# Convolution taps as split products, with per-part gathers and a reordered opening

## The edit

The near taps and `kv` are split into fp32r parts. A convolution becomes three fp32r products with the near taps over both halves at once (288 columns) and one plain product of 144 columns with the far taps. ScalarE writes the high part of `kv` and VectorE the low part, in rings of four heads, in steps 12 to 15 and 0 to 2. The taps are no longer held in full: they are loaded per head into a ring of four, and the gather that builds the Toeplitz rows is one per part, four in all. Heads 0 and 9 of the last group and its six heads of the tail stay plain. In the order of the slots, heads 0 to 2 stand later by one place: (12, 3), (13, 1) and (14, 0) instead of (12, 2), (12, 3) and (13, 1). In the opening two warming products go, the first projections are ordered so that products with high parts come first and each kind waits for its own operand, and on VectorE one preparation of weights and one addition stand inside step 1, behind the row maxima, instead of ahead of step 0.

```diff
-    for h, at in enumerate([(12, 2), (12, 3), (13, 1), (14, 2), (14, 3), (15, 0), (15, 1), (15, 3)]):
+    for h, at in enumerate([(12, 3), (13, 1), (14, 0), (14, 2), (14, 3), (15, 0), (15, 1), (15, 3)]):
         OWN[at] = ("conv", h)
...
+    PLAIN = (0, 9)
+    RING = 4
+    SPLIT = {12: (0, 1, 2), 13: (3, 4), 14: (5, 6, 7), 15: (8, 9)}
+    SPLIT_LAST = {12: (1, 2), 13: (3, 4), 14: (5, 6, 7, 8)}
+    SPLIT_FORMER = {0: (10, 11), 1: (12, 13, 14), 2: (15,)}
...
-        toeplitz = sb("toeplitz", [CH, 2 * P])
+        taps = sb("taps", [RING, 3, P], FR)
+        kv_hi = sb("kv_hi", [RING, KC, NB * TRI], FR)
+        kv_lo = sb("kv_lo", [RING, KC, NB * TRI], FR)
...
+        late_taps = arena[:, 0:2 * P * (CH - LATE)].rearrange("p (n m l) -> p n m l", m=2, l=P)
...
             def toeplitz_part(n):
 
                 if n == 0:
-                    sp.wait_ge(pad_ready, 1)
+                    sp.wait_ge(pad_split, 1)
                     sp.dma_start(pad_dram[:, :], pad_sb[0:CH, :]).then_inc(pad_stored, 16)
-                elif n == 1:
-                    sp.wait_ge(pad_stored, 16)
-                    sp.dma_start(rows_dram[:, :, :].rearrange("l h m -> h l m"),
-                                 bass.AP(pad_dram, P, [[3 * P, CH], [-1, P], [1, 2 * P]])).then_inc(rows_stored, 16)
+                    sp.dma_start(split_dram[0], pad_hi[0:CH, :].bitcast(F32)).then_inc(pad_stored, 16)
+                    sp.dma_start(split_dram[1], pad_lo[0:CH, :].bitcast(F32)).then_inc(pad_stored, 16)
+                    return
+                part = n - 1
+                if part == 0:
+                    sp.wait_ge(pad_stored, 48)
+                if part < 2:
+                    src = bass.AP(split_dram, P + part * CH * 2 * P, [[2 * P, CH], [-1, P], [1, P]])
                 else:
-                    sp.wait_ge(rows_stored, 16)
-                    sp.dma_start(toeplitz[:, :, :], rows_dram[:, :, :]).then_inc(toeplitz_loaded, 16)
+                    src = bass.AP(pad_dram, (4 - part) * P, [[3 * P, CH], [-1, P], [1, P]])
+                sp.dma_start(rows_dram[:, :, part].rearrange("l h m -> h l m"), src).then_inc(rows_stored, 16)
+
+            def load_taps(g, convs):
+
+                for n in convs:
+                    if g * CH + n >= RING:
+                        former = (g, n - RING) if n >= RING else (g - 1, n - RING + CH)
+                        sp.wait_ge(x_written, conv_turn(*former))
+                    parts = slice(2, 4) if g == LAST and n in PLAIN else slice(0, 3)
+                    o = taps[:, n % RING, 0:parts.stop - parts.start]
+                    sp.dma_start(o.rearrange("p m l -> p (m l)").bitcast(F32),
+                                 rows_dram[:, n, parts].rearrange("p m l -> p (m l)")).then_inc(taps_loaded[n % RING], 16)
+
+            def load_late_taps(convs):
+
+                sp.dma_start(late_taps[:, convs[0] - LATE:convs[-1] - LATE + 1],
+                             rows_dram[:, convs[0]:convs[-1] + 1, 2:4]).then_inc(late_taps_loaded, 16)
...
-                    if kind == "first" and h in (4, 6, 8):
-                        toeplitz_part(h // 2 - 2)
+                    if kind == "first" and 6 <= h < 11:
+                        toeplitz_part(h - 6)
+                    if kind != "first":
+                        load_taps(g - 1, {2: (11, 12), 3: (13, 14), 4: (15,)}.get(h, ()))
+                    if h == (12 if kind == "first" else 7):
+                        after(sp, rows_stored, 64 if kind == "first" else 0)
+                        load_taps(g, (0, 1, 2, 3))
+                    if h == 7 and last:
+                        load_late_taps((10, 11, 12, 13))
+                    if h == 9 and last:
+                        sp.wait_ge(x_written, bank_turn(kind, g, ("ctx", 1)))
+                        load_late_taps((14, 15))
+                    if h == 15 and not last:
+                        load_taps(g, (4, 5, 6))
...
+                    load_pair(10)
+                    load_pair(11)
+                    load_pair(12)
+                    load_taps(g, (4, 5))
+                    load_pair(14)
+                    load_taps(g, (6, 7))
+                    load_pair(15)
                 if not last:
                     load_split(g + 1, 0)
+                    load_taps(g, (7, 8, 9))
                     load_split(g + 1, 1)
+                    load_taps(g, (10,))
...
+            def kv_high(g, n):
+
+                act.wait_ge(kv_ready, 4 * g + n // QH + 1)
+                if g * CH + n >= RING:
+                    former = (g, n - RING) if n >= RING else (g - 1, n - RING + CH)
+                    act.wait_ge(x_written, conv_turn(*former))
+                nc.scalar.activation(kv_hi[:, n % RING], kv[:, (n // QH) % 2, :, n % QH].rearrange("p c b t -> p c (b t)"),
+                                     ACT.Copy).then_inc(kv_hi_ready, 1)
+
+            def kv_highs(kind, g, t):
+
+                for of, n in splits(kind, g, t):
+                    kv_high(of, n)
...
                     read_bank(kind, g, (t, 2))
+                    kv_highs(kind, g, t)
                     if runs(kind, t - 1):
                         exps(g, t - 1)
...
+            def kv_low(g, n):
+
+                dve.wait_ge(kv_hi_ready, split_count(g, n))
+                nc.vector.tensor_tensor(kv_lo[:, n % RING], kv[:, (n // QH) % 2, :, n % QH].rearrange("p c b t -> p c (b t)"),
+                                        kv_hi[:, n % RING].bitcast(F32), ALU.subtract).then_inc(kv_lo_ready, 1)
...
+                    if t < 13:
+                        kv_lows(kind, g, t)
...
+                    if t >= 13:
+                        kv_lows(kind, g, t)
+                    if kind == "first" and t == 3:
+                        dve.wait_ge(pad_hi_ready, 1)
+                        nc.vector.tensor_tensor(pad_lo[0:CH, :], pad_sb[0:CH, 0:2 * P], pad_hi[0:CH, :].bitcast(F32),
+                                                ALU.subtract).then_inc(pad_split, 1)
                     if kind == "first":
+                        if t == 1:
+                            prep_low(1)
+                            dve.wait_ge(ssm_loaded, 32)
+                            dve.wait_ge(pad_zeroed, 1)
+                            nc.vector.tensor_tensor(pad_sb[0:CH, P:P + 1], pad_sb[0:CH, P:P + 1], skip_sb[0:CH, :],
+                                                    ALU.add).then_inc(pad_ready, 1)
...
             prep_low(0)
-            prep_low(1)
-            dve.wait_ge(ssm_loaded, 32)
-            dve.wait_ge(pad_zeroed, 1)
-            nc.vector.tensor_tensor(pad_sb[0:CH, P:P + 1], pad_sb[0:CH, P:P + 1], skip_sb[0:CH, :],
-                                    ALU.add).then_inc(pad_ready, 1)
             group("first", 0, False)
...
-                pe.wait_ge(w_ready, 1)
-                pe.wait_ge(xT_ready, 1)
                 t = slice(0, 2 * P)
+                pe.wait_ge(w_hi_ready, 1)
+                pe.wait_ge(xT_hi_ready, 1)
                 for m in range(2):
                     for c in range(KC):
-                        three(bank_qk[m][:, t], w_hi[:, 0, m, c], w_lo[:, 0, m, c], xT_hi[:, c, t], xT_lo[:, c, t],
-                              c == 0, False)
+                        nc.tensor.matmul(bank_qk[m][:, t], w_hi[:, 0, m, c], xT_hi[:, c, t], start=c == 0, stop=False)
+                pe.wait_ge(w_ready, 1)
+                for m in range(2):
+                    for c in range(KC):
+                        nc.tensor.matmul(bank_qk[m][:, t], w_lo[:, 0, m, c], xT_hi[:, c, t], start=False, stop=False)
+                pe.wait_ge(xT_ready, 1)
+                for m in range(2):
+                    for c in range(KC):
+                        nc.tensor.matmul(bank_qk[m][:, t], w_hi[:, 0, m, c], xT_lo[:, c, t], start=False, stop=False)
+
+            def project_second_half(m):
+
+                t = slice(2 * P, 4 * P)
+                if m == 0:
+                    pe.wait_ge(xT_hi_ready, 2)
+                for c in range(KC):
+                    nc.tensor.matmul(bank_qk[m][:, t], w_hi[:, 0, m, c], xT_hi[:, c, t], start=False, stop=False)
+                    nc.tensor.matmul(bank_qk[m][:, t], w_lo[:, 0, m, c], xT_hi[:, c, t], start=False, stop=False)
+                if m == 0:
+                    pe.wait_ge(xT_ready, 2)
+                for c in range(KC):
+                    last = nc.tensor.matmul(bank_qk[m][:, t], w_hi[:, 0, m, c], xT_lo[:, c, t], start=False,
+                                            stop=c == KC - 1)
+                last.then_inc(qk_done[m], 1)
...
-            def convolve(g, h, o=bank_x):
-
-                if h % QH == 0:
-                    pe.wait_ge(kv_ready, 4 * g + h // QH + 1)
+            def plain_conv(h, near, far, o):
+
                 src = kv[:, (h // QH) % 2, :, h % QH].rearrange("p c b t -> p c (b t)")
                 n = NB * TRI
-                near, far = toeplitz[:, h, 0:P], toeplitz[:, h, P:2 * P]
```

(71 more changed lines are left out.)

## The program it belongs to

```python
x = x + attn(layernorm(x), w_qkv, w_o)

# second part: k = v = ctx, q = layernorm(x); here B = 16, H = 16, head_dim = 8, L = 256
kv = jnp.einsum('bhil,bhjl->bijhl', k_, v_)
kv_f = jnp.fft.rfft(kv, n=fft_size)
kernel_f = jnp.fft.rfft(ssm_kernel, n=fft_size)
y = jnp.fft.irfft(kv_f * kernel_f, n=fft_size)[..., :L]
out = y + kv * D[None, None, None, :, None]
out = jnp.einsum('bijhl,bhil->bjhl', out, q_)
x = x + out

# third part
x = x + einsum('bsi,oi->bso', layernorm(x), binarised(weight)) + bias
```

## The kernel as it stood

| | us |
|---|---|
| time, median of 3 runs (lowest to highest) | 550.7 (550.42 to 550.74) |
| the profiled execution, its own time | 550.96 |
| its span in the profile | 549.2 |
| TensorE busy | 542.5 |
| VectorE busy | 386.6 |
| ScalarE busy | 331.6 |
| GpSimd busy | 133.3 |

### One profiled run, no edit

The page is one execution under the profiler, slowest core; times in us unless marked ns, Lnnn a source line. Parts: engine busy times, 40 slices in busy tenths (PEclk is TensorE's granted clock), DMA queues, the critical chain, the costliest instruction groups (busy, mean ns, idle before and its releaser), DMA issues.

```text
span 549.2 us, 9828 instructions
## 1 busy us (share of the span) xinstructions
PE 542.5 (99%) x3457; PEld 487.3 (89%) x3457; DVE 386.6 (70%) x722; ACT 331.6 (60%) x972; POOL 133.3 (24%) x199
## 2 busy tenths in 40 slices
PE   8999999999999999999999999999999999999997
PEld 6888888898888888889888888899988889999996
DVE  5688666664767888654486899764457788863787
ACT  3777666666656665556566665655665666555623
POOL 4543385242110003523020002612201000352201
PEclk9999999999999999999999999999999999999999
DMA  7999473213122232116112232123212214225001
GB/s 244 287 341 353 140 217 137 78 38 116 40 78 77 99 95 77 40 39 192 64 53 78 77 116 78 38 78 115 78 40 78 76 39 145 89 78 154 0 2 39
DMA packets 46562, 57.70 MB, mean 105 GB/s; under 512 B 3473, under 2 KB 31537, under 8 KB 46385
## 3 DMA queue, kind: packets, MB, share of 16 engines
q1 hardware_dynamic: 46512, 57.07, 32.0%
HBM read 46.55 MB, written 12.61 MB: 108 GB/s over the span
## 4 chain that ended last, share of the span: by engine, by line
PE 92%; DVE 4%; ACT 2%; issue 1%; DMA 1%; POOL 0%; DVEq 0%; ACTq 0%
PE bank_s L1175 10%; PE bank_q L1089 5%; PE bank_v L1089 5%; PE bank_q L1087 5%; PE bank_o L1087 5%; PE bank_o L1089 5%; PE bank_v L1087 5%; PE bank_q L1088 5%; PE bank_o L1088 5%; PE bank_v L1088 5%; PE bank_k L1087 5%; PE bank_k L1089 5%; PE bank_k L1088 5%; PE bank_x L1253 3%; PE bank_c L1184 3%; PE bank_c L1186 3%
## 5 line engine op out<-in xcount | busy, mean ns | idle before, releaser
L461 POOL TENSOR_TENSOR shared<-ctx_T 128x256 f32<-128x256 f32 (+7 forms) x128 | 67.5, 562 | 230.4 <-DVE ln L813 161.6
L551 ACT ACTIVATE probs<-bank_s,neg_max 128x128 f32<-128x128 f32 x256 | 90.7, 369 | 53.7 <-DVE neg_max L758 53.6
L782 DVE TENSOR_TENSOR v_sb<-bank_c,v_sb 128x512 f32<-128x512 f32 x64 | 44.2, 691 | 61.3 <-PE bank_c L1186 60.1
L774 DVE TENSOR_TENSOR probs_lo<-probs,probs_hi 128x512 fp32r<-128x512 f32 x64 | 50.6, 790 | 35.3 <-ACT probs_hi L559 35.1
L1087 PE MATMUL bank_o<-wo_hi,vals_hi 128*128 128x256 f32 x252 | 71.1, 282 | 0.0
L1089 PE MATMUL bank_o<-wo_hi,vals_lo 128*128 128x256 f32 x252 | 70.6, 280 | 0.0
L1088 PE MATMUL bank_o<-wo_lo,vals_hi 128*128 128x256 f32 x252 | 70.6, 280 | 0.0
L569 ACT ACTIVATE vals_hi<-v_sb 128x512 fp32r<-128x512 f32 x63 | 39.7, 630 | 48.4 <-DVE v_sb L782 48.4
L1175 PEld LDWEIGHTS bank_s<-arena 128*128 128x128 f32 x512 | 65.3, 191 | 3.0
L1175 PE MATMUL bank_s<-arena 128*128 128x128 f32 x512 | 67.4, 274 | 0.0
L758 DVE TENSOR_REDUCE neg_max<-bank_s 128x4 f32<-128x512 f32 x64 | 44.1, 689 | 30.6 <-PE bank_s L1175 29.7
(11 more groups left out here) (214 smaller groups left out, 1271.6 us busy)
## 6 DMA issues: line engine op xcount, KB each, us to landing
w_hi<-split_weights SPq DMA_DIRECT2D x52, 256.0 KB, 2.6
w_lo<-split_weights SPq DMA_DIRECT2D x52, 256.0 KB, 2.9
w_raw<-in_L_attn_w_qkv SPq DMA_DIRECT2D x32, 128.0 KB, 3.5
split_weights<-w_hi SPq DMA_DIRECT2D x16, 256.0 KB, 2.9
split_weights<-w_lo SPq DMA_DIRECT2D x16, 256.0 KB, 4.1
arena<-in_x SPq DMA_DIRECT2D x8, 256.0 KB, 4.2
shared<-in_L_attn_w_qkv SPq DMA_DIRECT2D x8, 256.0 KB, 4.1
shared<-in_L_attn_w_o SPq DMA_DIRECT2D x8, 256.0 KB, 4.8
```

The source lines that it names most:

```text
L461: last = nc.gpsimd.tensor_tensor(o, k_i, k_j, ALU.mult)
L551: last = nc.scalar.activation(probs[:, b], bank_s[:, b * SEQ:(b + 1) * SEQ], ACT.Exp, bias=neg_max[:, h % 2, b:b + 1], accum_out=row_sum[: ...
L774: nc.vector.tensor_tensor(probs_lo[:, h % 2], probs[:, :, :], probs_hi[:, h % 2].bitcast(F32), ALU.subtract).then_inc(probs_lo_ready, 1)
L782: nc.vector.tensor_tensor(v, bank_c[:, :], v, ALU.mult).then_inc(vals_ready, 1)
```

## On the chip

Faster: a run takes 1.0% less time than it did.

The changed kernel takes 545.31 us (median of four runs, 544.59 to 545.55) against 550.72 us for the kernel before (550.42 to 550.8, four runs): ratio 0.9898, 95% interval 0.9886 to 0.991. The profiled execution has a span of 543.8 us, 5.4 us less than before.

A forecast was written before the change was run, and what follows sets the result against it. The prediction took TensorE to bound the kernel almost everywhere. Cheaper convolutions (5.0 to 5.6 us) and the opening (0.5 us) summed to about 5.9 us less, giving 544.8 us, range 542.8 to 548.6.

The forecast's parts named there:

- The bound: Whole kernel: TensorE, busy 542.5 of 549.2 us, bounds it almost everywhere, so cheaper products shorten the end unless new waits open.
- The price of a product: Convolutions on TensorE: 0.735 us per head in the old form, 0.645 in the new, 0.09 to 0.10 less.
- the strongest way to the other side: Split convolutions each wait 0.15 us or more for low part, taps or bank read: 8.4 us, 553.2 us; chance of slower 0.07.
- The four gathers and the loads of taps per head: Loads: gathers and 12 MB of taps stay off the path unless they hold back raw weights in the first group.
- The opening: Start of kernel: two warming products go and first projections wait only for high parts; 0.5 us gained.
- The cost of the copies: Splits on ScalarE and VectorE: about 0.41 us each, some 23 us on each engine, held by idle time.
- The term of the products: Convolutions on TensorE: 56 split ones, each 0.09 to 0.10 us cheaper, give 5.0 to 5.6 us.

## Afterwards

### Why the prediction was right

The main cause of the measured outcome is the cheaper form of the convolution's products on TensorE, the engine that bounds the kernel. With all convolutions put back to the plain form, their copies left out and the rest of the change kept (but for a third part of the taps, which is not loaded), the kernel takes 550.24 us against 545.31: 4.9 us of the gain of 5.4 us. With the copies made as well it takes 550.19 us, so the difference is that of the products.

**The bound.** The prediction took TensorE's busy share of 99% as the reason that a cheaper product shortens the end by its full amount. That holds. Between the starts of the value products of step 4 and of step 11 in every group, where no convolution stands, the changed kernel and the kernel before differ by 0.02 us or less.

**The price of a product.** It was put at 0.735 us per convolution for the old form and 0.645 for the new, by the starts of the products and by scaling split ones from 256 and 512 columns to 288. The timeline after shows 0.64 us. By the traces of the changed kernel and of one with all convolutions plain, from step 12 of the first group to step 15 of the last, 56 convolutions take 4.83 us more in the plain form, 0.086 us each. The prediction had 5.0 to 5.6 us; what is missing at the lower end is a wait of 0.36 us in the first group, described below. Without that wait the term is 5.2 us, 0.093 us for each.

The Trainium skill, in "FP8 and Floating Point Precision", in the section "TensorE Precision Notes", lets a true float32 product make four passes through the array. Here a plain product of 144 columns took 0.245 us and a split one of 288 columns 0.13 us; four passes over 144 columns against one over 288 would make a ratio of 2, and the trace gives 1.9, so it agrees. The single pass of a split product is an assumption here; that section has no number for it.

**What the strongest way to the other side needed.** The prediction named as the strongest way to a slower kernel that each split convolution waits 0.15 us or more for its low part, its taps or a later read of its bank. This did not come, except once: in step 15 of the first group TensorE stood 0.36 us, because ScalarE read the bank of the former convolution late, behind the high part of the values for which it had waited 1.67 us. With the copies made but not used the kernel takes 550.19 us, the same as without them (550.24), although ScalarE is busy for 18.6 us more and VectorE for 15.4. The four gathers and the loads of taps per head cost nothing that shows either: with the gathers, with two of the three parts of each load, with the new opening and with plain products, the time is that of the kernel before or slightly less (ratio 0.9991, interval 0.9982 to 1.0). The load of the third part was not tried by itself.

**The opening** was put at 0.5 us, and the runs do not settle it. Going back to the old opening costs 0.31 us by medians, but the intervals overlap, and both nothing and 0.5 us lie within the scatter of the runs. The first projection starts 0.48 us earlier than before in the traces. Of that about a quarter of a microsecond is given back in front of the first product with the value weights, where TensorE waits for VectorE's low part of those weights. That wait is not in every execution: of three other kernels with the same opening (all convolutions plain, copies made but not used, copies made three times) the trace of the last shows it, and those of the first two do not.

The further 0.37 us that the trace of the changed kernel gains from step 2 to step 3 of the first group are not the row maxima's doing either. With the whole old opening put back that distance is 5.47 us, against 5.48 in the changed kernel and 5.85 before. In the trace of the kernel before, VectorE runs 0.38 us later than in the one with the old opening put back, though the order is the same: the row maxima of step 1 start at 17.88 against 17.50, behind a low part of the value weights that took 1.59 us against 1.23. As only one trace of the kernel before was taken, it is open how often this happens.

**The cost of the copies** was put at 0.41 us each, 23 us on each engine. ScalarE's took 0.435 us. VectorE's took 0.528 on average, 27.0 us in all: half of them took 0.451 or less, the longest 1.565. Why some are slow was not tried. Nothing hung on it here.

In all, a gain of 5.9 us was forecast, to 544.8 us, and 5.4 us came, to 545.31. The term of the products was right to within a few tenths of a microsecond. The term of the opening is no larger than the scatter of the runs, so they neither confirm nor refute it.

### What to carry to other kernels

Where one engine is busy for 99% of the span, take the price of its instructions from the distance between their starts, over a stretch that begins and ends with the same kind of product. A change of a tenth of a microsecond per instance could be forecast here to a few tenths over the kernel. Work that moves to the other engines was free as it stood, and cost 32.6 us when it was tripled. It is not the busy share over the span that tells the two apart, but whether the lump of one step delays something that the bounding engine waits for. Where between one and three times the limit lies was not tried.

### What the runs showed of the hardware that was not expected

A stretch in which TensorE waits can cost more than the wait. With every copy made three times, TensorE was busy for 2.35 and then 1.71 of 3 us in two stretches behind each other, its granted clock fell to 0.50 and stayed there for over 6 us, 3 of them at full work. Similar gaps in the third group left the clock at 1.00 (the same view of the same kernel):

```profile
367.00:370.00 3.00, 1.63 (x8) 1.03 (x7) 2.86 (x11) 2.15 (x10) 0.14 (x1) 1.00 0.00 0
370.00:373.00 3.00, 2.00 (x10) 1.44 (x10) 2.97 (x8) 1.95 (x4) 3.00 (x5) 1.00 0.00 0
373.00:376.00 3.00, 2.44 (x19) 2.40 (x20) 2.62 (x4) 1.23 (x4) 3.00 (x6) 1.00 0.78 248
```

The Trainium skill, in "TensorE: Matmul & The Clock Gate", in the part on the HAM clock gate, says that the window in which the activity is watched runs free of the kernel, so that the moment of a transition varies. Two like gaps with unlike outcomes agree with that, and so do the four runs of this one kernel, two of them with a mean granted clock of 0.997 (576.8 us) and two with 0.994 (579.0 us). No run here moves a single gap to show it.

The start of the program differs between executions by more than the change of the opening is worth. The first twelve warming products took 4.28 us before and 5.49 us in the changed kernel, though they are the same instructions, and the mark of step 0 lies 0.7 us apart in the changed and the all-plain kernel, whose openings are the same. The column of the granted clock reads 1.00 there in all of them, but the products say otherwise. In the stretch from 4.6 to 5.6 us TensorE was at work throughout, on six products in the kernel before (first row, columns as above) and on four in the changed one (second row):

```profile
4.60:5.60 1.00, 1.00 (x6) 0.89 (x5) 0.96 (x6) 0.00 (x0) 0.53 (x1) 1.00 0.96 254
```

```profile
4.60:5.60 1.00, 1.00 (x4) 0.82 (x3) 0.93 (x6) 0.00 (x0) 0.71 (x1) 1.00 0.66 161
```

By their starts in the traces, the warming products of 512 columns begin 0.43 us apart at first, and later 0.22. The first distance is that of half speed: where the kernel with the tripled copies had a granted clock of 0.50, products of 512 columns started 0.42 us apart. The change to 0.22 comes at about 4.6 us in the kernel before, at about 5.5 in the all-plain kernel, and not before 7 us in the changed one, where the transposes that follow start 0.31 us later than in the all-plain kernel (7.00 against 6.69). So in these traces the distance between starts tells the speed of the first microseconds, and the recorded clock does not. Why the change comes at different times is not shown. For this reason traces are compared here by distances between marks.
